# Splitting the second dense layer's weights in steps 5 to 8, and loading the value-bias rows and the mask on SyncE's queue

## The chip, the cores and the metric

The kernel runs on all 8 cores of one Trainium2 chip. Each core computes 128 of the 4 x 256 query rows (two cores share a batch element) from the same weights; no core talks to another. The time is that of the slowest core, in device microseconds. Everything is 32-bit data. TensorE is PE in the profile, its weight load PEld, VectorE DVE, ScalarE ACT, GpSimd POOL, and SyncE, which issues most DMAs, SP.

## What is computed

A gated cross-attention of 16 heads of 16 dims, then two cross-attention layers of 16 heads of 128 dims on the same context, each with one learned key and value (`bias_k`, `bias_v`) behind the 256 context rows, then a dense pair with gelu:

```
a = layer_norm(ctx); x = x + tanh(gate) * (softmax(mask(x Wq.T (a Wk.T).T / 4)) (a Wv.T)) Wo.T
for l in 1, 2:
    h = layer_norm(x)                                  # 128 rows a core, 256 wide
    q, k, v = h wq + bq, ctx wk + bk, ctx wv + bv      # 16 heads of 128
    k, v = concat(k, bias_k), concat(v, bias_v)        # 257 tokens
    x = x + softmax(q k.T / sqrt(128)) v wo + bo
h = layer_norm(x)
out = x + gelu(h w_fc1 + b_fc1) w_fc2 + b_fc2
```

## The kernel before, in words

Products that need full precision are done as three passes of a rounded format (fp32r): an operand is split into a high part (`H`, a cast) and a low part (`L`, the rest), and the passes are H by H, H by L and L by H. The weights are split on the chip. For the key and value weights ACT makes the high part (L738) and POOL the low part (L1113). For the output weights `wo` DVE makes the high part (`split_wo_hi`, L946) and POOL the low part (`split_wo_lo`, L1122). For the second dense layer, `w2`, it is DVE again (L1051) and POOL (L1161), in `W2_PARTS` = 4 parts of 128x512; `W2_AT` is the step of the first part.

After the gated layer the work goes in steps `p`, one for each pair of heads: steps 0 to 7 are the first layer, 8 to 15 the second. Four heads are a quad, `n = p // 2`, and weights are loaded by quad. In a step PE does the scores of pair `p`, the transposes of the weights of pair `p - 1`, a fill (a projection of keys or values of a later pair, from `STEP_FILL`), the query projection of pair `p + 2`, the output product of pair `p - 2` and the value product of pair `p - 1`. Value product `p` waits for `aL` of pair `p - 1`; output product `p` for its own `aL`.

DVE's order in a step is written out by hand: in the middle of a layer `aL` of pair `p - 2` (L939), the score maxima `nb` (L899), `qL` of the next pair (L931), then, after ACT's exponentials (L748), the reciprocal `rs` (L903) and the scaling of `pr` (L906), the `woH` cast of half a quad, the low part or bias addition of the fill (`v`, L915, for a value fill; `kL`, L922, for a key fill), and in steps 10 to 13 a `w2H` cast. In the last step of a layer the maxima come ahead of `aL`. `STEP_FILL` has one value fill each in steps 5 to 8, none in 9 to 11 and one key fill each in 12 and 13. The loop of the first layer runs on to `p` = 8 for its last outputs, and the one of the second layer begins with `p` = 8.

POOL's order in a step is: `woL` of the half quad, in steps 0 and 8 the sum `xb` (L1156), the low parts of the key and value weights that `SPLITS` puts in this step (two pieces in steps 5 and 6, none in 7, one in 8), in steps 10 to 13 the `w2L` part, and in odd steps two short writes of key biases (L1103).

SP issues the loads on one queue in an order written out by hand at first, then sorted by a key that stands for a step (`later`); some wait for the buffer to be released. `wo` has one raw buffer of two halves, so a half is loaded when the one before it has been split. `w1` and `w2` wait only for the residual after the gated layer (`x_add`). Between the first loads SP waits for `beta_done`, a difference that POOL makes of the two value-bias rows `bv_s` (L1130), and stores it in DRAM; the next loads, key quad 1 and value quad 0, stand behind that wait. POOL then waits for the mask and makes `maskb`, which DVE needs for the first gated maxima (L978). `bv_s` and the mask are loaded from ACT's queue, ahead of its first layer norm.

Of the kernel before, what the change touches and what calls it, by code (L numbers as in the profile page):

```python
# [46 lines left out]
QW = QUAD * HD  # L47
QUADS = LAYERS * HEADS // QUAD
BW, BCOPIES = P, 8
# [12 lines left out]
KSLOTS = 5  # L62
PT_SLOTS = 4
WSLOTS = 2
W2_AT, W2_PARTS = 10, 4


C_LN = 0
# [64 lines left out]
def build_program(nc, x_rows, x_t, ctx_rows, ctx_t, mask_rows, cols, ident_in, w0q, w0k, w0v, w0o,  # L133
                  wv, wk, wq, wo, bv_rows, out_rows, w1, w2, out):
    with ExitStack() as ctx:
# [13 lines left out]
        def ring_bank(item):  # L149
# [25 lines left out]
        bv_s, beta_s = sb("bv_s", [BPARTS, 2, BW]), sb("beta_s", [BPARTS, BW])  # L175
# [25 lines left out]
        mask8, maskb = sb("mask8", [P, SEQ], U8, gated), sb("maskb", [P, SEQ], F32, gated)  # L201
# [13 lines left out]
        d_mask, d_x, d_rows, d_w1, d_w2, d_out = [  # L215
            sem("d_" + n) for n in ("mask", "x", "rows", "w1", "w2", "out")]
# [4 lines left out]
        d_bv, d_rows_out = sem("d_bv"), sem("d_rows_out")  # L221
# [87 lines left out]
        def flat(ap):  # L309
            return ap.rearrange("p a b -> p (a b)")  # L310
# [4 lines left out]
        @block.sync  # L315
        def _(sp):
            def load_wv(n):
                if n >= 2:
                    sp.wait_ge(wv_hi[(n - 2) % WSLOTS], split_count(n - 2, 2))
                    sp.wait_ge(wv_lo[(n - 2) % WSLOTS], split_count(n - 2, 2))  # L320
                sp.dma_start(wv_raw[:, n % 2, :], wv[n]).then_inc(d_wv[n % 2], 16)

            def load_wk(n):
                if n >= 2:
                    sp.wait_ge(wk_hi[(n - 2) % WSLOTS], split_count(n - 2, 2))
                    sp.wait_ge(wk_lo[(n - 2) % WSLOTS], split_count(n - 2, 2))
                sp.dma_start(wk_raw[:, n % 2, :], wk[n]).then_inc(d_wk[n % 2], 16)

            def load_wk_pair(n, h):
                sp.dma_start(weight_half(K, quad_view(wk_raw[:, n, :]), h),  # L330
                             weight_half(K, quad_view(wk[n]), h)).then_inc(d_wk_pair[n][h], 16)

            def load_beta(n):
                if n >= BSLOTS:
                    sp.wait_ge(v_add, TT * (n - BSLOTS) + TT)
                if n == 0:
                    sp.wait_ge(d_rows_out, 16)
                src = beta_rows[0, n]
                sp.dma_start(beta[:, n % BSLOTS, :], bass.AP(tensor=src.tensor, offset=src.offset, ap=[
                    [QUADS * QW, BCOPIES], [0, P // BCOPIES], [1, QW]])).then_inc(d_beta[n % BSLOTS], 16)  # L340

            def load_wq(n):
                if n >= 2:
                    sp.wait_ge(q_mm, 2 * (n - 2) + 2)
                sp.dma_start(wq_raw[:, n % 2, :], wq[n]).then_inc(d_wq[n % 2], 16)

            def load_wo(n, h):
                if n >= 1:
                    sp.wait_ge(wo_hi, 2 * n + h - 1)
                    sp.wait_ge(wo_lo, 2 * n + h - 1)  # L350
                sp.dma_start(half(wo_raw, h), half(wo[n], h)).then_inc(d_wo[h], 16)


            def load_rows():
                sp.dma_start(flat(rows_b[:, :, :]), bass.AP(tensor=out_rows.tensor, offset=out_rows.offset,
                                                            ap=[[0, P], [1, (LAYERS + 1) * HID]])).then_inc(d_rows, 16)

            def load_w1():
                sp.wait_ge(x_add, 1)
                sp.dma_start(flat(w1_s[:, :, :]), w1).then_inc(d_w1, 16)  # L360

            def load_w2():
                sp.wait_ge(x_add, 1)
                sp.dma_start(flat(w2_s[:, :, :]), w2).then_inc(d_w2, 16)

            sp.dma_start(flat(c_rows[:, :, :]), ctx_rows).then_inc(d_crows, 16)
            sp.dma_start(x[:, :], x_rows).then_inc(d_x, 16)
            sp.dma_start(prm[:, :], cols).then_inc(d_prm, 16)
            sp.dma_start(flat(w0q_s[:, :, :]), w0q).then_inc(d_w0q, 16)
            sp.dma_start(flat(w0k_s[:, :, :]), w0k).then_inc(d_w0k, 16)  # L370
            sp.dma_start(flat(w0v_s[:, :, :]), w0v).then_inc(d_w0v, 16)
            load_wk_pair(0, 0)
            load_wk_pair(0, 1)
            sp.wait_ge(beta_done, 1)
            sp.dma_start(bass.AP(tensor=beta_rows.tensor, offset=beta_rows.offset, ap=[
                [BW, BPARTS], [QUADS * QW, BCOPIES], [1, BW]]),
                beta_s[:, :].unsqueeze(1).to_broadcast([BPARTS, BCOPIES, BW])).then_inc(d_rows_out, 16)
            load_wk_pair(1, 0)
            load_wk_pair(1, 1)
            load_wv(0)  # L380
            load_beta(0)
            load_wv(1)
            sp.dma_start(flat(w0o_s[:, :, :]), w0o).then_inc(d_w0o, 16)
            load_beta(1)

            done_at = {item[:2]: step for step in sorted(SPLITS) for item in SPLITS[step]}
            later = [(2 * (n - 1) + h, load_wo, n, h) for n in range(1, QUADS) for h in range(2)]
            for n in range(2, QUADS):
                later += [(done_at[V, n - 2], load_wv, n), (BETA_AT[n], load_beta, n),
                          (done_at[K, n - 2], load_wk, n), (2 * (n - 2) - 1, load_wq, n)]  # L390
            later += [(-8, load_wq, 0), (-6, load_wq, 1), (-5, load_wo, 0, 0), (-5, load_wo, 0, 1)]
            later += [(5, load_w2), (7, load_w1), (-4.5, load_rows)]
            for step, load, *quad in sorted(later, key=lambda entry: entry[0]):
                load(*quad)
            sp.wait_ge(f2_add, 1)
            sp.dma_start(out, res[:, :]).then_inc(d_out, 16)
            sp.wait_ge(d_out, 16)
# [306 lines left out]
        def _(act):  # L704
# [85 lines left out]

            act.wait_ge(consts, 2)
            load_table(ACT.Sqrt, 0)
            for i in range(2):
                act.dma_start(bv_s[:, i, :], bass.AP(tensor=bv_rows.tensor, offset=bv_rows.offset + i * QW, ap=[
                    [2 * QW, QUADS], [BW, QW // BW], [1, BW]])).then_inc(d_bv, 16)
            act.dma_start(mask8[:, :], mask_rows).then_inc(d_mask, 16)
            norm_deviation(0)
            load_table(ACT.Exp, 1)
            act.wait_ge(d_prm, 16)
# [29 lines left out]
            for l in range(LAYERS):  # L829
                first, last = l * LP, (l + 1) * LP - 1  # L830
# [25 lines left out]
            p = PAIRS - 1  # L856
# [20 lines left out]
        def _(dve):  # L877
# [140 lines left out]
            for l in range(LAYERS):  # L1018
                first, last = l * LP, (l + 1) * LP - 1
                if l == 0:  # L1020
                    dve.wait_ge(o0_mm, 1)
                    dve.scalar_tensor_tensor(x[:, :], o_ps[:, 0:HID], prm[:, C_GATE:C_GATE + 1], x[:, :],
                                             ALU.mult, ALU.add).then_inc(x_add, 1)
                else:
                    dve.wait_ge(o_mm, l * LP)
                    dve.wait_ge(xb_add, l)
                    dve.tensor_tensor(x[:, :], o_ps[:, 0:HID], xb[:, :], ALU.add).then_inc(x_add, 1)
                dve.wait_ge(x_add, l + 1)
                norm_stats([x[:, :]], TT + l)
                norm_root(l + 1, 1)  # L1030
                norm_scale(l + 1, [x[:, :]], [xn[:, :]])
                fill_lo(END_FILL[l]["output"] + END_FILL[l]["norm"])
                query_lo(first)
                fill_lo(END_FILL[l]["queries"])
                for p in range(first, min(last + 2, PAIRS - 2)):
                    if first + 2 <= p < last:
                        values_lo(p - 2)
                    if p <= last:
                        maxima(p)
                    if p < last:  # L1040
                        query_lo(p + 1)
                    if last <= p <= last + 1:
                        values_lo(p - 2)
                    if p <= last:
                        normalise(G0 + p)
                        split_wo_hi(p // 2, p % 2)
                    fill_lo(STEP_FILL[p] if p <= last else END_FILL[l + 1]["transposes"])
                    if W2_AT <= p < W2_AT + W2_PARTS:
                        i = p - W2_AT
                        dve.wait_ge(d_w2, 16)  # L1050
                        dve.tensor_copy(w2_part(w2H, i), w2_part(w2_s, i)).then_inc(w2_hi, 1)  # L1051
                    if p == last + 1:
                        values_lo(p - 1)
                        fill_lo(END_FILL[l + 1]["values"])

            p = PAIRS - 1
# [177 lines left out]
```

## Time and profile before

| what | before |
|---|---|
| median of 3 runs | 150.75 us (150.18 to 164.51) |
| the profiled execution | 150.23 us |
| its span, slowest core (all cores 146.7 to 148.4) | 148.4 us |
| granted TensorE clock, all cores | 1.00 |
| PE busy | 141.5 us (95%) |
| DVE busy | 102.7 us (69%) |
| ACT busy | 102.4 us (69%) |
| POOL busy | 72.4 us (49%) |
| moved by DMA | 23.69 MB, 160 GB/s over the span |
| chain that ended last | PE 56%, DVE 20%, issue 9%, ACT 8%, DMA 4% |
| loads of `bv_s` and mask on ACT's queue | 2 of 16 KB, 1 of 32 KB |

The busy times are of the slowest core. They are unions of intervals, so a PE that is busy all the time is one whose matmuls follow each other without a hole, not one at its peak. The span goes from the first to the last instruction; the execution's time has 1.8 us more around it.

### The profile page before, as it was taken

What the parts mean: (1) busy time and instruction counts of PE and PEld (TensorE: products, weight loads), DVE (VectorE), ACT (ScalarE), POOL (GpSimd) and SP (SyncE); (2) the same over time, 40 slices, a digit from 0 to 9 for tenths busy, and PEclk for the clock granted to TensorE, in tenths of its full rate; (3) what the DMA queues carried; (4) which work ended last, traced back from release to release, by engine and by line L of the source; (5) the groups of instructions that cost most, each with busy time, mean ns of one, the idle gap of its engine ahead of it and who ended that gap; (6) DMA issues with size and microseconds to landing.
All of it is one profiled execution on the core that took longest, in us unless ns stands there. A gap on an engine that the chain in (4) does not pass through costs nothing.

```text
span 148.4 us, 3289 instructions; the slowest of 8 cores (146.7 to 148.4 us)
## 1 busy us (share of the span) xinstructions
PE 141.5 (95%) x1084; PEld 128.2 (86%) x1084; DVE 102.7 (69%) x325; ACT 102.4 (69%) x276; POOL 72.4 (49%) x81
## 2 busy tenths in 40 slices
PE   6889999999999999999999999999999997999992
PEld 5787987777787999999899899999899996979992
DVE  0628758887666588867898757468888889943571
ACT  4448879977997568779967665757887765636550
POOL 3046785483693015666999920004869946300000
PEclk9999999999999999999999999999999999999999
DMA  4898998679996088387955973009753221000001
GB/s 116 171 284 203 226 294 242 253 213 332 189 321 211 4 157 199 96 242 213 298 187 151 316 231 116 4 0 351 202 175 131 71 71 47 28 0 0 4 0 35
DMA packets 9745, 23.69 MB, mean 160 GB/s; under 512 B 1088, under 2 KB 2816, under 8 KB 9472
## 3 DMA queue, kind: packets, MB, share of 16 engines
q1 hardware_dynamic: 9504, 23.41, 54.5%
q8 instruction: 9, 0.15, 0.4%
q10 hardware_dynamic: 224, 0.07, 0.2%
q14 instruction: 8, 0.07, 0.2%
HBM read 23.21 MB, written 0.26 MB: 158 GB/s over the span
## 4 chain that ended last, share of the span: by engine, by line
PE 56%; DVE 20%; issue 9%; ACT 8%; DMA 4%; SPq 1%; ACTq 0%; DVEq 0%
PE ring L445 7%; PE ring L266 6%; ACT pr L748 6%; PE ring L268 6%; PE ring L267 6%; PE a_ps L607 6%; DVE pr L906 5%; PE pt_ps L515 4%; DMA w0q_s<-w0q 4%; PE ring L691 3%; DVE nb L899 3%; DVE s L978 2%; PE o_ps L266 2%; PE o_ps L268 2%; PE o_ps L267 2%
## 5 line engine op out<-in xcount | busy, mean ns | idle before, releaser
L1122 POOL TENSOR_TENSOR woL<-wo_raw,woH 128x512 fp32r<-128x512 f32 x15 | 19.5, 1303 | 37.5 <-DVE woH L946 37.5
L1113 POOL TENSOR_TENSOR wvL<-wv_raw,wvH 128x512 fp32r<-128x512 f32 x16 | 20.4, 1285 | 6.2 <-ACT wvH L738 6.2
L1113 POOL TENSOR_TENSOR wkL<-wk_raw,wkH 128x512 fp32r<-128x512 f32 x16 | 20.3, 1288 | 4.6 <-ACT wkH L738 4.6
L906 DVE TENSOR_SCALAR_CACHE_REDUCE pr<-pr,rs 128x256 f32<-128x256 f32 x48 | 21.1, 477 | 0.8
L748 ACT ACTIVATE pr<-sc,nb 128x257 f32<-128x257 f32 x32 | 14.9, 475 | 6.1 <-DVE nb L899 5.8
L266 PE MATMUL ring<-ctxH,wkH 128*128 128x256 f32 x64 | 19.1, 299 | 0.0
L756 ACT ACTIVATE pt<-pt_ps 128x512 f32<-128x512 f32 x24 | 14.2, 592 | 5.4 <-PE pt_ps L515 5.4
L268 PE MATMUL ring<-ctxH,wkL 128*128 128x256 f32 x64 | 17.8, 279 | 0.0
L267 PE MATMUL ring<-ctxL,wkH 128*128 128x256 f32 x64 | 17.8, 278 | 0.0
L445 PE MATMUL ring<-hT,wq_raw 128*128 128x128 f32 x128 | 16.9, 275 | 0.0
L607 PE MATMUL a_ps<-pt,v 128*128 128x128 f32 x120 | 16.0, 276 | 0.8 <-DVE aL L939 0.8
L922 DVE SCALAR_TENSOR_TENSOR kL<-ring,kH 128x512 fp32r<-128x512 f32 x16 | 11.0, 688 | 8.2 <-ACT kH L763 8.2
L445 PEld LDWEIGHTS ring<-hT,wq_raw 128*128 128x128 f32 x128 | 15.8, 191 | 0.3
L607 PEld LDWEIGHTS a_ps<-pt,v 128*128 128x128 f32 x120 | 14.6, 191 | 1.4 <-issue 1.4
L515 PE MATMUL pt_ps<-ident,pr 128*128 128x128 f32 x96 | 15.1, 279 | 0.7 <-DVE pr L906 0.2
L783 ACT ACTIVATE aH<-a_ps,prm 128x128 fp32r<-128x128 f32 x30 | 9.4, 366 | 7.0 <-PE a_ps L607 6.9
L266 PE MATMUL ring<-wvH,ctxH 128*128 128x512 f32 x32 | 13.8, 431 | 0.0
L515 PEld LDWEIGHTS pt_ps<-ident,pr 128*128 128x128 f32 x96 | 10.6, 141 | 3.5 <-DVE pr L906 2.7
L903 DVE RECIPROCAL rs<-sm 128x2 f32<-128x2 f32 x24 | 4.0, 166 | 13.0 <-ACT pr L748 12.9
L267 PE MATMUL ring<-wvL,ctxH 128*128 128x512 f32 x32 | 12.6, 395 | 0.0
L268 PE MATMUL ring<-wvH,ctxL 128*128 128x512 f32 x32 | 12.6, 395 | 0.0
L266 PEld LDWEIGHTS ring<-ctxH,wkH 128*128 128x128 f32 x64 | 12.0, 188 | 0.2
(132 smaller groups left out, 377.6 us busy)
## 6 DMA issues: line engine op xcount, KB each, us to landing
wv_raw<-wv SPq DMA_DIRECT2D x8, 512.0 KB, 7.7
wq_raw<-wq SPq DMA_DIRECT2D x8, 512.0 KB, 6.5
wo_raw<-wo SPq DMA_DIRECT2D x16, 256.0 KB, 4.7
wk_raw<-wk SPq DMA_DIRECT2D x6, 512.0 KB, 7.6
beta<-beta_rows SPq DMA_DIRECT2D x8, 256.0 KB
w_s<-w SPq DMA_DIRECT2D x2, 1024.0 KB, 8.7
wk_raw<-wk SPq DMA_DIRECT2D x4, 256.0 KB, 6.8
w0o_s<-w0o SPq DMA_DIRECT2D x1, 512.0 KB, 11.0
```

The lines of the kernel that those rows point to most:

```text
L266: pe.matmul(dst, lhs[0], rhs[0], start=first, stop=False)
L267: pe.matmul(dst, lhs[0], rhs[1], start=False, stop=False)
L268: return pe.matmul(dst, lhs[1], rhs[0], start=False, stop=last)
L445: mm = pe.matmul(dst[:, h * P:(h + 1) * P], wq_raw[:, n % 2, c:c + HD], hT[:, kt, :], start=kt == 0, stop=kt == KT - 1)
L515: mm = pe.transpose(pt_ps[:, c:c + P], pr[:, s % 2, h, tt * P:(tt + 1) * P], ident[:, :])
L607: mm = pe.matmul(heads_bank(p, h), v[:, n % VSLOTS, tt, hh * HD:(hh + 1) * HD], pt[:, (G0 + p) % PT_SLOTS, (h * TT + tt) * P:(h * TT + tt ...
L748: e = act.activation(pr[:, s % 2, h, 0:width], src[:, h, 0:width], ACT.Exp, bias=nb[:, s % 2, h:h + 1], scale=scale, accum_out=sm[:, s % 2 ...
L756: act.activation(pt[:, s % PT_SLOTS, :], pt_ps[:, :], ACT.Copy).then_inc(pt_cp, 1)
L906: t = dve.tensor_scalar(pr[:, s % 2, h, 0:SEQ], pr[:, s % 2, h, 0:SEQ], rs[:, s % 2, h:h + 1], None, ALU.mult, ALU.add, accum_out=told[:, ...
L922: dve.scalar_tensor_tensor(kL[:, n % KSLOTS, hh:hh + 2, 0:SEQ], ring_bank((K, p))[:, :].rearrange("p (h t) -> p h t", h=2), SCALE, as_f32( ...
L1113: pool.tensor_tensor(weight_half(kind, lo[:, n % WSLOTS], h), weight_half(kind, quad_view(raw[:, n % 2, :]), h), as_f32(weight_half(kind, ...
L1122: pool.tensor_tensor(half(flat(woL[:, n % 2]), h), half(wo_raw[:, :], h), as_f32(half(flat(woH[:, n % 2]), h)), ALU.subtract).then_inc(wo_ ...
```

## The change

`W2_AT` goes from 10 to 5, so the four `w2H` casts of DVE and the four `w2L` subtractions of POOL are done in steps 5, 6, 7 and 8. The added condition `p <= last` keeps the first layer's loop, which also runs through `p` = 8, from doing the part of step 8 a second time. The load of `w2` gets the sort key 1.5 in place of 5: it is issued behind `beta` of quad 5 and ahead of the first half of `wo` of quad 2. The two loads of the value-bias rows and the load of the mask go from ACT's queue to SP's, between `w0k` and `w0v`.

```diff
--- before.py
+++ after.py
@@ -62,7 +62,7 @@
 KSLOTS = 5
 PT_SLOTS = 4
 WSLOTS = 2
-W2_AT, W2_PARTS = 10, 4
+W2_AT, W2_PARTS = 5, 4
 
 
 C_LN = 0
@@ -368,6 +368,10 @@
             sp.dma_start(prm[:, :], cols).then_inc(d_prm, 16)
             sp.dma_start(flat(w0q_s[:, :, :]), w0q).then_inc(d_w0q, 16)
             sp.dma_start(flat(w0k_s[:, :, :]), w0k).then_inc(d_w0k, 16)
+            for i in range(2):
+                sp.dma_start(bv_s[:, i, :], bass.AP(tensor=bv_rows.tensor, offset=bv_rows.offset + i * QW, ap=[
+                    [2 * QW, QUADS], [BW, QW // BW], [1, BW]])).then_inc(d_bv, 16)
+            sp.dma_start(mask8[:, :], mask_rows).then_inc(d_mask, 16)
             sp.dma_start(flat(w0v_s[:, :, :]), w0v).then_inc(d_w0v, 16)
             load_wk_pair(0, 0)
             load_wk_pair(0, 1)
@@ -389,7 +393,7 @@
                 later += [(done_at[V, n - 2], load_wv, n), (BETA_AT[n], load_beta, n),
                           (done_at[K, n - 2], load_wk, n), (2 * (n - 2) - 1, load_wq, n)]
             later += [(-8, load_wq, 0), (-6, load_wq, 1), (-5, load_wo, 0, 0), (-5, load_wo, 0, 1)]
-            later += [(5, load_w2), (7, load_w1), (-4.5, load_rows)]
+            later += [(1.5, load_w2), (7, load_w1), (-4.5, load_rows)]
             for step, load, *quad in sorted(later, key=lambda entry: entry[0]):
                 load(*quad)
             sp.wait_ge(f2_add, 1)
@@ -790,10 +794,6 @@
 
             act.wait_ge(consts, 2)
             load_table(ACT.Sqrt, 0)
-            for i in range(2):
-                act.dma_start(bv_s[:, i, :], bass.AP(tensor=bv_rows.tensor, offset=bv_rows.offset + i * QW, ap=[
-                    [2 * QW, QUADS], [BW, QW // BW], [1, BW]])).then_inc(d_bv, 16)
-            act.dma_start(mask8[:, :], mask_rows).then_inc(d_mask, 16)
             norm_deviation(0)
             load_table(ACT.Exp, 1)
             act.wait_ge(d_prm, 16)
@@ -1045,7 +1045,7 @@
                         normalise(G0 + p)
                         split_wo_hi(p // 2, p % 2)
                     fill_lo(STEP_FILL[p] if p <= last else END_FILL[l + 1]["transposes"])
-                    if W2_AT <= p < W2_AT + W2_PARTS:
+                    if p <= last and W2_AT <= p < W2_AT + W2_PARTS:
                         i = p - W2_AT
                         dve.wait_ge(d_w2, 16)
                         dve.tensor_copy(w2_part(w2H, i), w2_part(w2_s, i)).then_inc(w2_hi, 1)
```

## Rows read from the trace of the kernel before

**Rows 1.** Busy time by stage (us, each engine, PEclk, DMA share, GB/s).

```profile
70.00:82.00 12.00, 12.00 (x91) 11.18 (x90) 10.26 (x32) 9.48 (x29) 11.61 (x13) 1.00 0.68 213
...
109.00:127.00 18.00, 17.11 (x142) 16.31 (x141) 16.08 (x49) 12.13 (x38) 12.87 (x10) 1.00 0.31 105
```

**Rows 2.** Timeline of DVE, steps 4 to 7: start us, us, instruction [idle before, releaser].

```profile
71.45 0.77 DVE L946 CAST woH<-wo_raw 128x512 fp32r<-128x512 f32 x1
72.14 0.60 DVE L939 SCALAR_TENSOR_TENSOR aL<-a_ps,prm,aH 128x128 fp32r<-128x128 f32 x2
72.66 0.68 DVE L899 TENSOR_REDUCE nb<-sc 128x2 f32<-128x514 f32 x1
...
74.43 0.17 DVE L903 RECIPROCAL rs<-sm 128x2 f32<-128x2 f32 x1 [0.57 <-ACT pr L748]
...
75.44 0.99 DVE L946 CAST woH<-wo_raw 128x512 fp32r<-128x512 f32 x1
76.35 0.68 DVE L915 TENSOR_TENSOR v<-ring,beta 128x512 f32<-128x512 f32 x1
76.95 0.59 DVE L939 SCALAR_TENSOR_TENSOR aL<-a_ps,prm,aH 128x128 fp32r<-128x128 f32 x2
...
81.25 0.68 DVE L899 TENSOR_REDUCE nb<-sc 128x2 f32<-128x514 f32 x1
...
83.42 0.17 DVE L903 RECIPROCAL rs<-sm 128x2 f32<-128x2 f32 x1 [0.98 <-ACT pr L748]
...
85.41 0.59 DVE L939 SCALAR_TENSOR_TENSOR aL<-a_ps,prm,aH 128x128 fp32r<-128x128 f32 x2
```

**Rows 3.** Timeline of POOL, steps 4 and 5.

```profile
73.64 2.51 POOL L1113 TENSOR_TENSOR wkL<-wk_raw,wkH 128x512 fp32r<-128x512 f32 x2
76.51 1.30 POOL L1122 TENSOR_TENSOR woL<-wo_raw,woH 128x512 fp32r<-128x512 f32 x1 [0.36 <-DVE woH L946]
...
80.25 0.21 POOL L1103 TENSOR_SCALAR kH<-kbH 128x8 fp32r<-128x8 f32 x1
```

**Rows 4.** Timeline of PE, the last transposes and value products of layer one.

```profile
84.57 0.66 PE L515 MATMUL pt_ps<-ident,pr 128*128 128x128 f32 x4
...
86.48 1.05 PE L607 MATMUL a_ps<-pt,v 128*128 128x128 f32 x8
```

**Rows 5.** Timeline of DVE, steps 8, 10, 13 and 14.

```profile
101.95 0.69 DVE L915 TENSOR_TENSOR v<-ring,beta 128x512 f32<-128x512 f32 x1
...
109.30 0.42 DVE L1051 CAST w2H<-w_s 128x512 fp32r<-128x512 f32 x1
...
123.66 1.13 DVE L1051 CAST w2H<-w_s 128x512 fp32r<-128x512 f32 x1
...
125.32 0.59 DVE L939 SCALAR_TENSOR_TENSOR aL<-a_ps,prm,aH 128x128 fp32r<-128x128 f32 x2
```

**Rows 6.** Timeline of POOL, steps 8 and 13.

```profile
102.11 1.27 POOL L1122 TENSOR_TENSOR woL<-wo_raw,woH 128x512 fp32r<-128x512 f32 x1 [15.86 <-DVE woH L946]
...
123.22 1.29 POOL L1122 TENSOR_TENSOR woL<-wo_raw,woH 128x512 fp32r<-128x512 f32 x1 [2.36 <-DVE woH L946]
```

**Rows 7.** Timeline of PE, the value products in step 14.

```profile
126.05 1.13 PE L607 MATMUL a_ps<-pt,v 128*128 128x128 f32 x8 [0.80 <-DVE aL L939]
```

**Rows 8.** DMA: the issue between 64 and 65.5; rate in 0.3 us slices of 96:108.

```profile
wo_raw<-wo SPq DMA_DIRECT2D x1, 256.0 KB, 5.6
...
GB/s 0 0 0 0 0 0 0 0 0 0 0 0 0 0 109 96 232 300 410 423 533 328 410 437 437 437 437 437 219 14 96 150 294 362 280 171 102 89 48 27
```

**Rows 9.** Timeline of the start: ACT's queue, POOL, PE and DVE.

```profile
1.07 1.33 ACTq L794 DMA_DIRECT2D bv_s<-bv_rows  x1
...
7.21 0.44 POOL L1130 TENSOR_TENSOR beta_s<-bv_s 32x128 f32<-32x128 f32 x1 [4.78 <-DMA bv_s<-bv_rows]
...
7.86 2.05 PE L486 MATMUL ring<-xt,w0q_s 128*128 128x128 f32 x8 [0.40 <-DMA w0q_s<-w0q]
...
12.63 0.42 DVE L978 CUSTOM_DVE_ANT_0 s<-sc,maskb 128x256 f32<-128x256 f32 x1
```

## The prediction

> **What bounds the kernel now.** I read the busy time of stages first. Between 70 and 82 us (steps 4 to 7, in the first layer) PE is busy for the whole stretch, and between 109 and 127 us (steps 10 to 14) for 17.1 of 18 us, with DVE at 16.1; the granted clock is 1.00 in both [rows 1]. So PE sets the pace wherever its inputs are ready, and DVE is next in line, close behind. The only large hole of PE after the start is in the second of these stretches: it idles for 0.80 us before the value products at 126.05, released by DVE's `aL` [rows 7]; it could have gone on at 125.25.
>
> Then I read DVE's timeline, to see what a step of DVE is made of. Before step 5 there is no slack on DVE: from the score maxima `nb` of step 5 (72.66) it waits only for ACT's exponentials, 1.77 us from `nb` to the reciprocal `rs` (74.43), another 1.01 to the cast `woH` (75.44); then come the value addition `v` (0.60 until `aL`), `aL` (0.52, from 72.14 to 72.66), and the next `nb` [rows 2]. Whatever is put into this loop delays the next softmax.
>
> Last I set DVE's casts beside POOL. A 128x512 cast takes 0.42 us when POOL is idle (109.30) but 1.13 at 123.66 [rows 5]. POOL's `woL` runs from 123.22 for 1.29, to 124.51 [rows 6], and the cast ends at 124.79, 0.28 later. In step 5 `woH` needs 0.99 (75.44 to 76.43) [rows 2]; POOL's pair of `wkL` ends at 73.64 + 2.51 = 76.15 [rows 3], again 0.28 earlier. So a cast that meets a POOL subtraction ends 0.28 us after that subtraction, and the next DVE instruction starts 0.08 before that end (76.35). POOL's `woL` in turn starts 0.08 after the end of `woH` (76.43, 76.51).
>
> **The change, part by part.** *The w2 splits.* Four casts (L1051) and four POOL subtractions (L1161, 1.28 us each, as the other 128x512 pieces) leave steps 10 to 13 and go to steps 5 to 8. In all of 5 to 8 a value fill is queued between `woH` and the new cast. So the cast asks 0.60 us after `woH`, when `woL` is already running: all four new casts are late ones. In the old place steps 10 and 11 had nothing in between, and the cast was over before `woL` began.
>
> Step 5: `v` at 76.35, the cast asks at 76.95, `woL` runs until 76.51 + 1.30 = 77.81, the cast ends at 78.09, `aL` starts at 78.01 instead of 76.95, `nb` of step 6 at 78.53, `rs` at 80.30 [rows 2, 3].
>
> Step 6: `woH` asks at 81.31. POOL now does two `wkL` (78.09 to 80.60) and the moved `w2L` (to 81.88), so `woH` ends at 82.16 and `v` starts at 82.08. Two short key-bias writes (first 0.21 [rows 3]) follow on POOL, `woL` from about 82.5 to 83.78. The new cast asks at 82.68, ends at 84.06, and `nb` of step 7 starts at 83.98, not 81.25. `rs`: 85.75, where it was 83.42 [rows 2].
>
> Step 7: `woH` asks at 86.76. POOL does two `wvL` (84.06 to 86.57) and `w2L` (to 87.85); `woH` ends at 88.13, `v` runs 88.05 to 88.65, `woL` 88.21 to 89.50, the cast ends at 89.78 and `aL` of step 6 starts at 89.70, not 85.41 [rows 2].
>
> What is late next is PE: transposes of step 7 start 1.15 after `rs` (83.42 to 84.57 [rows 2, 4]), and the last value products of the layer need that `aL`; they start 0.73 after it, as at 126.05 after 125.32 [rows 5, 7]. So they go from 86.48 [rows 4] to 90.43: **+3.95**. Behind them queue both output products, the layer norm and the whole second layer. With casts of 0.34 (0.42 less the overlap of 0.08) the two of steps 5 and 6 would cost step 7 about 0.3, since its `nb` to `rs` takes 2.17 and not 1.77, so 0.40 are in hand: that is the lower bound.
>
> The Trainium skill (page "SBUF — State Buffer", section "SBUF: two separate sides") says that the port pair shared by VectorE and GpSimd is locked for a whole instruction by whoever starts first, and the other waits it out. The trace agrees, with the two ends 0.28 us behind POOL's. A plain stretching to 1.05 per cast, without the two waits of `woH` for `w2L`, would give +3.2 in place of +3.95.
>
> *Second layer.* Step 8 has `v` at 101.95 and `woL` from 102.11 to 103.38: the cast ends at 103.66 and `nb` of step 9 slips by 1.03 [rows 5, 6]. POOL still has the output-bias sum (half a piece, by area an estimated 0.64), one `wkL` and `w2L` to do, until about 106.9; step 9's `woH` asks at 105.33 + 1.03 = 106.36 by the same loop and loses 0.4 more: DVE +1.4. Step 10 gets back 0.34, so step 11's softmax, and PE's transposes of it, slip by 1.43 - 0.34 = 1.1. From there PE runs without a hole, as the late casts of steps 12 and 13 no longer delay `aL`: it is ready for the value products at 125.25 + 1.1 = 126.35. Against 126.05 this is **+0.3**: the hole of 0.80 is closed, and step 8 spends more than that. Bounds: -0.8 if step 8's cast is hidden, +0.6 if all of the 1.4 stays.
>
> *The w2 load.* By its new sort key 1.5 it is issued behind the beta of quad 5 and ahead of `wo` of quad 2, first half, which was issued at 64.51 and landed 5.6 us later, at 70.1 [rows 8]. DVE asks for it at 71.45 [rows 2]: 1.35 us of slack. The first-layer loads share one queue, and 1.05 MB at 437 GB/s, the steady rate of the w1 load [rows 8], is 2.4 us; at the stage's mean of 213 GB/s [rows 1] it is 4.9. So that half lands at 72.5 to 75.0. At 72.5, POOL's pieces of step 4 are done, the cast needs 0.34 and `aL` starts at 72.9 instead of 72.14: +0.8; at 75.0, +3.3; nothing if w2 slips through the gaps. Near the lower end, since the w1 row is the same transfer in size: **+1.0**. It adds fully, since step 5 has no slack on DVE. Queued behind the waiting `woH`: `aL` of step 3 and the maxima of step 5.
>
> The Trainium skill (page "DMA: Bandwidth & Descriptors", section "Queues, rings and completion order") says that each DMA engine consumes its ring in order. If so, the half waits for all of w2 (+0.8 or more); if it could pass, the term is 0. No row before shows such a pair.
>
> *The start.* Three issues (two of `bv`, the first 1.33 us long) leave ACT's queue, where nothing waited, and go to SP ahead of `w0v`. Good: 64 KB less beside `w0q`, for which PE waits until 7.86. Bad: POOL's `beta_s`, which waited for `bv` until 7.21, now has `bv` behind `w0q` (in at about 7.8) and `w0k` (256 KB, 1.2 us at 213 GB/s), so from about 9, and SP's own wait on `beta_s` holds back key quad 1 and value quad 0 as long. The mask has time, the first masked maxima run at 12.63 [rows 9]. At 213 GB/s 64 KB are 0.3 us. From -0.3 to +1.8 (the whole delay); I take **0**, since `w0v` and the first two key halves, 768 KB or 3.6 us of transfer, are queued ahead and cover the delay. Without that cover ACT's splits of key quad 1 are late next.
>
> Sum against the profiled execution (150.23 us, span 148.4, which is 1.8 around it): 150.2 + 3.95 + 0.3 + 1.0 + 0 = 155.45, so **155.5**. The median of the three runs shown is 150.75, 0.5 higher; the sum stays on the profiled one.
>
> **Rivals.** *Half of the blocks are missed.* Two meetings are close: in step 6 the cast asks within 0.2 us of `woL`'s start, in step 7 `woH` within 0.2 of `w2L`'s. Whoever comes first goes first. Each miss gives back about 1: 153.5 to 154.5.
>
> *Not slower: the casts are cheap.* If the cast runs at 0.34 beside POOL, the first layer loses 0.3, the second gains 0.80 - 0.34 = 0.46, the load costs 0 to 0.8: 150.0 to 150.8. It decides where casts in steps 5 to 8 stay under 0.5 us. Against it: 1.13 and 0.99 in the rows. *A true gain* is bounded: the hole of 0.80 and 0.3 at the start give 149.1, so over 2% faster has no place in these rows.
>
> *The load decides.* If `wo` lands at 75.0, the load costs 3.3 in place of 1.0 and the sum is 157.8.
>
> *The change doesn't bite in the first layer,* as PE has slack: it would need DVE to be ahead of PE, which rows 2 deny.
>
> **Numbers.** Forecast 0.55; half missed 0.2; cheap casts or a small gain 0.17; load 0.08. Range 151.0 to 157.4, which takes in the missed blocks and most of the load. About 2% is what a measurement of this kernel can tell from no change: slower means above 153.5. From nearly all of the forecast, half of the half-missed and the load: slower 0.68; same 0.28; faster 0.04, for what I have overlooked.
>
> **What would show it.** Right: four L1051 casts of some 1 us, `woH` of steps 6 and 7 near 0.9 and 1.4; PE waiting for DVE before the outputs and value products of steps 5 to 7; DVE idle on a DMA ahead of `woH` in step 4; no hole before the value products of step 13. Wrong: casts near 0.4, `wo` landing before 71.4, or key quad 1 late at the start by more than 1 us.

## The result, and the profile after

The changed kernel takes 160.03 us (median of 4 runs, 158.79 to 169.55) where the kernel before, beside it, takes 151.05: a ratio of 1.0588 [1.0437, 1.0738]. It is slower by about 9 us, on the forecast side, but beyond the range, which ended at 157.4. The profiled execution took 158.79 us and its slowest core has a span of 157.0 us, 8.6 more than before. Executions in which the cores of a die ran at a granted clock near 0.83, or which took over 1.5% more than the fastest of their kernel, are left out of every ratio; where only one or two remain, as in three of the experiments below, a time is given without an interval.

| what | before | after |
|---|---|---|
| profiled execution | 150.23 us | 158.79 us |
| span of the slowest core (all cores) | 148.4 (146.7 to 148.4) | 157.0 (153.8 to 157.0) |
| PE busy | 141.5 us (95%) | 144.8 us (92%) |
| DVE, ACT, POOL busy | 102.7, 102.4, 72.4 us | 104.4, 102.5, 72.4 us |
| chain that ended last | PE 56%, DMA 4% | PE 37%, DMA 21% |

The page of the kernel after: the rows of its 40 slices (3.9 us each), then the chain that ended last.

```profile
PE   6999999989999999999299897999789999999993
...
PEclk9999999999999999999857999999999999999999
...
PE 37%; DMA 21%; DVE 20%; issue 8%; ACT 6%; SPq 5%; POOL 1%; DVEq 0%; ACTq 0%
DMA wk_raw<-wk 8%; DMA wo_raw<-wo 8%; ACT pr L752 6%; PE ring L449 5%; DVE pr L906 4%; PE a_ps L611 4%; PE ring L266 4%; PE ring L268 4%; PE ring L267 4%; DVE nb L899 3%; DMA beta_rows<-beta_s 3%; PE pt_ps L519 3%; DVE woH L946 2%; PE ring L695 2%; DMA bv_s<-bv_rows 2%
```

PE, which had one hole of 0.80 us after the start, now has a slice at 2 tenths, and the granted clock falls behind it. The same stages as [rows 1], with one between them (window, length, busy time of PE, PEld, DVE, ACT and POOL, PEclk, DMA share, GB/s):

```profile
70.00:82.00 12.00, 9.06 (x57) 8.50 (x56) 5.70 (x20) 5.75 (x20) 6.91 (x9) 0.80 0.70 242
82.00:98.00 16.00, 14.02 (x93) 12.70 (x93) 13.03 (x31) 9.37 (x24) 13.14 (x12) 0.93 0.43 133
109.00:127.00 18.00, 16.72 (x141) 15.98 (x140) 15.16 (x51) 13.95 (x43) 12.39 (x11) 1.00 0.52 185
```

DVE's timeline of the kernel after in steps 4 to 7, the answer to [rows 2] (ACT's and PE's lines are 4 higher than before, the w2H cast is still L1051):

```profile
77.17 0.43 DVE L946 CAST woH<-wo_raw 128x512 fp32r<-128x512 f32 x1 [4.94 <-DMA wo_raw<-wo]
...
78.04 0.68 DVE L899 TENSOR_REDUCE nb<-sc 128x2 f32<-128x514 f32 x1
...
80.82 0.87 DVE L946 CAST woH<-wo_raw 128x512 fp32r<-128x512 f32 x1
81.61 0.68 DVE L915 TENSOR_TENSOR v<-ring,beta 128x512 f32<-128x512 f32 x1
82.21 1.12 DVE L1051 CAST w2H<-w_s 128x512 fp32r<-128x512 f32 x1
83.26 0.60 DVE L939 SCALAR_TENSOR_TENSOR aL<-a_ps,prm,aH 128x128 fp32r<-128x128 f32 x2
83.78 0.68 DVE L899 TENSOR_REDUCE nb<-sc 128x2 f32<-128x514 f32 x1
...
86.55 0.70 DVE L946 CAST woH<-wo_raw 128x512 fp32r<-128x512 f32 x1
...
87.76 1.22 DVE L1051 CAST w2H<-w_s 128x512 fp32r<-128x512 f32 x1
88.91 0.68 DVE L899 TENSOR_REDUCE nb<-sc 128x2 f32<-128x514 f32 x1
...
91.68 1.19 DVE L946 CAST woH<-wo_raw 128x512 fp32r<-128x512 f32 x1
...
93.39 1.12 DVE L1051 CAST w2H<-w_s 128x512 fp32r<-128x512 f32 x1
94.44 0.60 DVE L939 SCALAR_TENSOR_TENSOR aL<-a_ps,prm,aH 128x128 fp32r<-128x128 f32 x2
```

Two costs stand here, one behind the other. DVE waits 4.94 us for the first half of `wo` of quad 2: the maxima of step 5 are at 78.04, before at 72.66 [rows 2], so +5.38, of which 0.69 was there already at the maxima of step 4 (68.54 before, 69.23 after). From those maxima to `aL` of pair 6 it then takes 16.40 us (78.04 to 94.44) where it took 12.75 (72.66 to 85.41): three casts of 1.1 to 1.2 us, and `woH` of steps 6 and 7 at 0.70 and 1.19.

POOL over the same steps, beside [rows 3]: it has next to no gap in steps 5 and 6, and the `woH` of 91.68 ends 0.28 us behind the `w2L` of 91.32 (to 92.59).

```profile
81.77 1.28 POOL L1122 TENSOR_TENSOR woL<-wo_raw,woH 128x512 fp32r<-128x512 f32 x1 [0.36 <-DVE woH L946]
83.00 2.72 POOL L1113 TENSOR_TENSOR wkL<-wk_raw,wkH 128x512 fp32r<-128x512 f32 x2
85.68 1.27 POOL L1161 TENSOR_TENSOR w2L<-w_s,w2H 128x512 fp32r<-128x512 f32 x1
...
88.66 2.69 POOL L1113 TENSOR_TENSOR wvL<-wv_raw,wvH 128x512 fp32r<-128x512 f32 x2
91.32 1.27 POOL L1161 TENSOR_TENSOR w2L<-w_s,w2H 128x512 fp32r<-128x512 f32 x1
```

PE after, in the same steps, and step 14's value products, which answer to [rows 7]:

```profile
78.17 0.58 PE L266 MATMUL o_ps<-woH,aH 128*128 128x256 f32 x1 [2.94 <-DVE aL L939]
...
95.18 1.02 PE L611 MATMUL a_ps<-pt,v 128*128 128x128 f32 x7 [1.29 <-DVE aL L939]
...
134.78 1.05 PE L611 MATMUL a_ps<-pt,v 128*128 128x128 f32 x8
```

The last value products of layer one go from 86.48 [rows 4] to 95.18, +8.70; that is 5.38 and 3.32 more. Behind them little happens. The maxima of step 8 are 8.77 later (98.82 before, 107.59 after), the value products of step 14, now without a hole ahead of them, 8.73 (126.05 to 134.78), the end 8.6.

### The profile page after: what moved, and what is told of

It reads as the page before. It is cut to its first block, busy times and chain, and to the rows that moved or that the text cites. A ratio compares the mean times of both kernels' runs of the same rounds, so it can differ in the third digit from the quotient of the medians.

```text
span 157.0 us, 3289 instructions; the slowest of 8 cores (153.8 to 157.0 us)
## 1 busy us (share of the span) xinstructions
PE 144.8 (92%) x1084; PEld 131.1 (84%) x1084; DVE 104.4 (66%) x325; ACT 102.5 (65%) x276; POOL 72.4 (46%) x81
## 4 chain that ended last, share of the span: by engine, by line
PE 37%; DMA 21%; DVE 20%; issue 8%; ACT 6%; SPq 5%; POOL 1%; DVEq 0%; ACTq 0%
DMA wk_raw<-wk 8%; DMA wo_raw<-wo 8%; ACT pr L752 6%; PE ring L449 5%; DVE pr L906 4%; PE a_ps L611 4%; PE ring L266 4%; PE ring L268 4%; PE ring L267 4%; DVE nb L899 3%; DMA beta_rows<-beta_s 3%; PE pt_ps L519 3%; DVE woH L946 2%; PE ring L695 2%; DMA bv_s<-bv_rows 2%
## 5 line engine op out<-in xcount | busy, mean ns | idle before, releaser
L611 PE MATMUL a_ps<-pt,v 128*128 128x128 f32 x120 | 16.9, 286 | 1.3 <-DVE aL L939 1.3
L611 PEld LDWEIGHTS a_ps<-pt,v 128*128 128x128 f32 x120 | 15.5, 200 | 1.8 <-issue 1.7
L787 ACT ACTIVATE aH<-a_ps,prm 128x128 fp32r<-128x128 f32 x30 | 9.4, 365 | 10.9 <-PE a_ps L611 10.8
L519 PE MATMUL pt_ps<-ident,pr 128*128 128x128 f32 x96 | 15.6, 286 | 0.9 <-DVE pr L906 0.7
L519 PEld LDWEIGHTS pt_ps<-ident,pr 128*128 128x128 f32 x96 | 10.8, 144 | 4.0 <-DVE pr L906 3.7
L266 PE MATMUL ring<-wvH,ctxH 128*128 128x512 f32 x32 | 14.1, 441 | 0.0
L266 PE MATMUL o_ps<-woH,aH 128*128 128x256 f32 x30 | 9.8, 327 | 3.6 <-DVE aL L939 3.6
## 6 DMA issues: line engine op xcount, KB each, us to landing
w_s<-w SPq DMA_DIRECT2D x2, 1024.0 KB, 10.0
```

The lines of the kernel that those rows point to most:

```text
L266: pe.matmul(dst, lhs[0], rhs[0], start=first, stop=False)
L519: mm = pe.transpose(pt_ps[:, c:c + P], pr[:, s % 2, h, tt * P:(tt + 1) * P], ident[:, :])
L611: mm = pe.matmul(heads_bank(p, h), v[:, n % VSLOTS, tt, hh * HD:(hh + 1) * HD], pt[:, (G0 + p) % PT_SLOTS, (h * TT + tt) * P:(h * TT + tt ...
```

## The experiments

The theory: the loss is the sum of a load that stands wrong and of the casts that meet POOL's subtractions, and the start costs nothing. The rivals: one of them makes the other, the start matters, or the traffic of `w2` costs wherever it stands. The first three runs make one part of the change alone, on the kernel before.

**The start alone.** The loads of `bv_s` and of the mask as in the change's second and third diff pieces, nothing else.

> The kernel before with the value-bias rows and the mask on SyncE's queue between the gated key and value weights, and nothing else. Theory A: the first masked maxima come within 1 us of before, early or late, and the time is within 0.5 of the kernel before. Theory C (the start is the source of the excess): 0.7 to 1.5 slower, with ACT's splits of the first key quads waiting for a DMA and the gated stage ending later by as much.

Ratio 1.0009 [0.9976, 1.0043]: no cost shows. `bv_s` does land later, as forecast: POOL's `beta_s` starts at 7.2 us before, at 7.9 in the kernel after and at 8.4 in this run (medians of the eight cores). The chain that ended last goes through `bv_s`, `beta_rows` and a key load in this run too (DMA 14%), and yet it takes the time of before. So of the 33 us of DMA in the chain of the kernel after, the 20.8 us of these three are no loss; the 11.9 us of `wo` are where to look.

**The load alone.**

```diff
-            later += [(5, load_w2), (7, load_w1), (-4.5, load_rows)]
+            later += [(1.5, load_w2), (7, load_w1), (-4.5, load_rows)]
```

> The kernel before with one edit: the w2 load gets the sort key 1.5, so it stands ahead of wo of quad 2. Splits stay in steps 10 to 13, the start is unchanged. Theory A (the load is the mis-sized term): DVE waits for a DMA ahead of woH in step 4, by some 4 to 5 us as in the changed kernel; PE had about 1.1 us in hand there, so the time is 3 to 4 above the kernel before, 153.3 to 154.3, and PE has a hole of about 3 us with a lower granted clock behind it. Theory B (the load costs about 1, as predicted, and the excess comes from the casts together with the clock): DVE's wait is under 1.5 us and the time within 0.5 of the kernel before. Theory C (the start delays all loads, and so this one): no wait for a DMA in step 4, since the start is as before.

Ratio 1.0339 [1.0265, 1.0413], by which the load costs 5.1 us. DVE's timeline on core 4, a row of step 4 and the maxima of step 5, which come 9.13 us after those of step 4 (70.34) where they took 4.12 before (68.54 to 72.66):

```profile
78.61 0.43 DVE L946 CAST woH<-wo_raw 128x512 fp32r<-128x512 f32 x1 [5.28 <-DMA wo_raw<-wo]
79.47 0.68 DVE L899 TENSOR_REDUCE nb<-sc 128x2 f32<-128x514 f32 x1
```

Five of the eight cores wait 4.7 to 5.3 us there, the other three 2.6 to 3.5. Theory A has the mechanism and not the time: it said 153.3 to 154.3 us, and the four executions took 155.15 to 157.20. One line of the load order costs more than the whole of the splits.

**The casts alone.** In place of `w2` the splits read `rows_b`, which is there early; the load stays in its old place.

```diff
-W2_AT, W2_PARTS = 10, 4
+W2_AT, W2_PARTS = 5, 4
...
-                        dve.wait_ge(d_w2, 16)
-                        dve.tensor_copy(w2_part(w2H, i), w2_part(w2_s, i)).then_inc(w2_hi, 1)
+                        dve.wait_ge(d_rows, 16)
+                        dve.tensor_copy(w2_part(w2H, i), rows_b[:, 0:2, :]).then_inc(w2_hi, 1)
...
```

> The kernel before with the four w2H casts and w2L subtractions in steps 5 to 8; they read the output-bias rows, which lie in SBUF long before, in place of w2 (so the second dense product is left out of the result: its split weights are those of other data), and the w2 load keeps its old place. Theory A: the casts are late ones, 1.0 to 1.2 us each, woH of steps 6 and 7 wait for w2L, and the last value products of the first layer come 3.3 to 4.0 late; the second layer gives back about 0.2: 153.3 to 154.3. If casts were merely stretched and woH didn't wait, 152.5. Theory B (the casts are the whole loss): 157 or more. If the casts are hidden: 150 to 150.8.

Ratio 1.022 [1.014, 1.0299], so the casts cost 3.3 us. They take 1.14, 1.22, 1.12 and 1.12 us, and `nb` of step 5 to `aL` of pair 6 takes 16.55 us (73.76 to 90.31 on core 7). The three parts add up: 3.4%, 2.2% and 0.1% make 5.7% of the change's 5.9%. The intervals reach 0.3 to 0.8 points to either side of the parts and 1.5 of the change, so a small share for the rival in which one makes the other isn't excluded by this sum.

**Order on DVE or room on POOL?** In the change, the cast goes ahead of the fill, so that it asks before `woL` has begun.

```diff
-                    fill_lo(STEP_FILL[p] if p <= last else END_FILL[l + 1]["transposes"])
                     if p <= last and W2_AT <= p < W2_AT + W2_PARTS:
                         i = p - W2_AT
                         dve.wait_ge(d_w2, 16)
                         dve.tensor_copy(w2_part(w2H, i), w2_part(w2_s, i)).then_inc(w2_hi, 1)
+                    fill_lo(STEP_FILL[p] if p <= last else END_FILL[l + 1]["transposes"])
```

> The changed kernel with the w2H cast ahead of the fill instead of behind it, so that it follows woH directly, before woL has begun. Theory A (a late cast waits for POOL's woL): the casts of steps 5 to 8 take 0.4 to 0.5 us, the first layer ends 1.8 to 3 earlier than in the changed kernel, and the time falls from 158.8 to 156 to 157; the wait for wo in step 4 stays. Rival (the cost of the moved splits lies in POOL's added w2L, or in the load alone): casts stay near 1 or the time stays above 158.

My theory missed: 159.13 us, ratio 1.0532 [1.0462, 1.0603] to before, which gains under one us on the change where I expected two to three. DVE on core 4:

```profile
82.54 0.41 DVE L1050 CAST w2H<-w_s 128x512 fp32r<-128x512 f32 x1
...
86.77 1.34 DVE L946 CAST woH<-wo_raw 128x512 fp32r<-128x512 f32 x1
88.03 0.41 DVE L1050 CAST w2H<-w_s 128x512 fp32r<-128x512 f32 x1
...
91.73 0.75 DVE L946 CAST woH<-wo_raw 128x512 fp32r<-128x512 f32 x1
92.41 1.51 DVE L1050 CAST w2H<-w_s 128x512 fp32r<-128x512 f32 x1
```

The casts of steps 5 and 6 are short, as expected, but the waiting moves: step 6's `woH` now meets the `w2L` of step 5 (86.53 to 87.82), step 7's cast that of step 6 (92.17 to 93.65). With a `woL`, two pieces of keys or values and a `w2L` POOL has about 5.2 us of work in a step that takes about five, so DVE met a piece of it in both orders. Two runs further on take POOL's third piece away.

**Why is a half of `wo` so late?** `w2` is 1 MB a core (the profile's row has 1024.0 KB; the 512 KB in the first expectation below are wrong). Its bytes explain 2.4 us at the rate I had taken, the half came 7 us late. In the queue `w2` follows the value-bias rows of quad 5, which are read in packets of 2 KB. The halves of `wo` (256 KB over 128 partitions) come in packets of 2 KB too, so the packet size alone does not set those rows apart. The next run keeps the change's place for `w2` and moves the rows away.

```diff
-BETA_AT = {2: -7, 3: -5.2, 4: -1, 5: 1, 6: 6, 7: 8}
+BETA_AT = {2: -7, 3: -5.2, 4: -1, 5: 3.5, 6: 6, 7: 8}
...
```

> The kernel before with the w2 load at the change's place (sort key 1.5) and with the load of the value-bias rows of quad 5, which stood right ahead of it on SP's queue, moved behind the loads of step 3 (sort key 3.5 instead of 1). Splits stay where they were. Tells apart why the first half of wo of quad 2 lands 7 to 9 us late when the bytes of w2 are worth 2.4 us. Theory A (the slow 2-KB reads of the value-bias rows just ahead hold w2 and then wo on some of the 16 engines): wo lands by about 73 us, DVE's wait for it in step 4 falls from about 5 us to 0.5 to 1.5 us, time about 1 us above before. Theory B (w2 itself, 512 KB read by all cores at once, is slow wherever it stands): the wait stays at 4 to 5 us and the time at about 155.5 to 156.5 us.

155.16 us, ratio 1.024 [1.0169, 1.0312]. The place is right and the time is not. These are rows of the loads issued in a window: first in the kernel after (core 4; `w2` issued at 62.44, the half of `wo` at 65.21), median us from issue to landing at the end.

```profile
w_s<-w SPq DMA_DIRECT2D x1, 1024.0 KB, 14.0
beta<-beta_rows SPq DMA_DIRECT2D x1, 256.0 KB
...
wo_raw<-wo SPq DMA_DIRECT2D x1, 256.0 KB, 11.9
```

Then with the bias rows moved (core 4; `w2` issued at 60.81, the half of quad 2 at 64.24, and at 73.79, right behind the bias rows, the first half of quad 3):

```profile
w_s<-w SPq DMA_DIRECT2D x1, 1024.0 KB, 9.2
...
wo_raw<-wo SPq DMA_DIRECT2D x1, 256.0 KB, 6.7
...
wo_raw<-wo SPq DMA_DIRECT2D x1, 256.0 KB, 9.2
```

Without the bias rows ahead, `w2` lands 9.2 us after its issue in place of 14.0 (on all cores 7.5 to 9.8 in place of 11.7 to 14.4), and the half behind it takes 6.7 in place of 11.9 and 5.6 before [rows 8]. DVE's wait in step 4 is 0.5 us at most on every core. But the half that now stands behind the bias rows takes 9.2 us where it took 3.9 before, and step 6's `woH` waits for it instead:

```profile
83.05 0.43 DVE L946 CAST woH<-wo_raw 128x512 fp32r<-128x512 f32 x1 [2.99 <-DMA wo_raw<-wo]
```

So the lateness follows the bias rows, which were harmless only as long as nothing large stood between them and a half that is wanted at once. The packets in the trace show where the time goes: `w2` is 128 packets of 8 KB, and in the kernel after (core 4) 64 of them start between 65.6 and 69.5 us, the other 64 between 71.4 and 75.0, and at most 10 are in flight at once, as on every other core. With the bias rows moved, all 128 start between 64.1 and 69.4, with up to 21 in flight (17 to 21 on all cores). So one half of `w2` comes behind the other. With the load alone 10 or 11 are in flight at most on the five cores that waited 4.7 to 5.3 us, and 14 on the two that waited least. Why the bias rows do this is not shown: their access pattern begins with 8 copies (`BCOPIES`) and that of `w2` with 128 partitions, so it may be that they occupy eight of the 16 engines alone, but the trace doesn't name a packet's engine and no run changes `BCOPIES`.

The next two move `w2` and leave the bias rows: ahead of them (key 0.9, behind the first half of quad 1), and behind the half of quad 2 (key 2).

```diff
-            later += [(5, load_w2), (7, load_w1), (-4.5, load_rows)]
+            later += [(0.9, load_w2), (7, load_w1), (-4.5, load_rows)]
```

> The kernel before with the w2 load at sort key 0.9: behind the first half of wo of quad 1, ahead of its second half, the query weights of quad 3 and the value-bias rows of quad 5. Theory A (only the place behind the slow bias rows and ahead of a half that is wanted at once is bad): w2 lands by about 62 us, wo of quad 2 on time, no wait of DVE over 0.5 us in steps 2 to 5, time within 0.5 us of before. Theory B (w2 delays whatever stands behind it by 5 us or more): the second half of wo of quad 1 or the next loads land 5 us or more late, and a wait of 1 us or more shows in steps 2 to 4; time 152 us or more.

> The kernel before with the w2 load at sort key 2: one place further than the change puts it, behind the first half of wo of quad 2 and the value weights of quad 6. Theory A (what costs is that the half that is wanted at 71.5 us stands behind w2): DVE's wait in step 4 is gone, the second half of wo of quad 2 (wanted at about 75.4 us, issued at about 71 us) waits 0 to 2 us, time 150.5 to 152.5 us. Theory B (the traffic of w2 in this stretch costs wherever it stands): a wait of 3 us or more moves to step 5, time 154 us or more.

Early: ratio 0.9999 [0.9955, 1.0044], the time of theory A. But that ratio is of six executions (150.3 to 151.7 us); three more, with no core at a granted clock under 0.98, took 153.3 to 154.2 and are not in it, and the nine together have a mean of 151.9 against 151.1 before. No compared execution of before was above 152.1, so in this place the load is hidden in most executions and not in all. The other signs of theory A failed: `w2` lands between 63.3 and 69.3 on the eight cores (56.26 + 9.1 = 65.4 on core 6) and not by 62, and in the profiled execution, one of the three, five cores waited over 0.5 us for `wo` in steps 2 to 4, core 5 longest, 3.12 us in step 2. Behind: one execution could be compared, 152.53 us, against a median of 151.54. Cores 1 and 4, at full clock, waited 1.8 us in step 4 and 1.4 in step 5, so theory A's range for step 5 holds, though the wait in step 4 isn't gone. Neither place costs what the change's does. The waits row of core 1 (total, times, longest):

```profile
DVE woH L946 <- DMA wo_raw<-wo: 3.2, 2, 1.8
```

**The casts again, with the load out of the way.** Three versions of the change have `w2` at key 0.9. The first has the change's splits. In the others POOL's `w2L` stays in steps 10 to 13, with the cast behind the fill in one and ahead of it in the other.

```diff
-                    if W2_AT <= p < W2_AT + W2_PARTS:
-                        i = p - W2_AT
+                    if 10 <= p < 10 + W2_PARTS:
+                        i = p - 10
                         pool.wait_ge(w2_hi, i + 1)
```

> The change with the w2 load at sort key 0.9, where the kernel before with the load at that place took the time of before. Theory A (the change's price is the sum of a load that stands wrong, worth about 5 us, and of the shared casts, worth about 3.3 us): only the casts remain, about 154 to 155 us, ratio to before 1.018 to 1.030; no wait of DVE over 2 us for wo in step 4. Theory B (the two amplify each other, so that the stretch is paid for either way): 156.5 us or more. Theory C (the hole behind the load is what makes the casts collide): 152 us or less.

> The change with the load at sort key 0.9 and POOL's w2L subtractions left in steps 10 to 13, the w2H casts late behind the fill as in the change. With the other three it separates the order on DVE from the third piece on POOL. Theory A (both matter: the late cast meets woL whatever POOL does next, the woH of the next step no longer meets w2L): casts of 1.1 us, woH of 0.7 us, about 151.5 to 153 us, between the runs with both and with neither. Theory B (the third piece alone is the price): within 0.5 us of the run with the cast ahead of the fill. Theory C (the late cast alone is the price): within 0.5 us of the run with the splits whole, about 154.5 us.

> The change with the load at sort key 0.9, the w2H cast ahead of the fill, and POOL's w2L subtractions left in steps 10 to 13 as before (only the DVE casts are in steps 5 to 8). Theory A (the price of the early splits is POOL's third piece, which the next woH meets): casts of 0.4 us and woH of steps 6 and 7 at 0.7 us or less, time 149.8 to 151.5 us. Theory B (DVE's own extra 0.4 us a step is the price): 152 us or more with casts of 0.4 us.

The splits whole: one comparable execution, 154.54 us, against 150.77 to 151.68 of before; the load's 5 us are gone and the casts' 3 remain. The profiled execution took 156.96 us, which would be theory B's, but there only core 4 is long (155.2, the others 151.0 to 152.2), and it is 3 us late already at the maxima of step 0 (55.24, the others 51.10 to 52.28), ahead of every moved split. Late cast with `w2L` away: 156.04 us, 1.0277 [1.0163, 1.0391], above my 151.5 to 153. But the early load shows in it: the slowest core, 5, waited 3.53 and 0.83 us for `wo` and has a span of 154.3, where cores 3, 4 and 6, without such waits, have 149.6 to 150.4. Cast first with `w2L` away: ratio 0.9988 [0.9949, 1.0027], the time of before, from six executions; a seventh took 153.45 us.

To keep the load out, I compare `nb` of step 5 to `aL` of pair 6, on one core each that has no wait for `wo` between:

| cast | `w2L` of POOL | nb of step 5 | aL of pair 6 | between |
|---|---|---|---|---|
| none (kernel before) | none | 72.66 | 85.41 | 12.75 |
| behind the fill | in steps 5, 6 | 72.31 | 88.85 | 16.54 |
| ahead of the fill | in steps 5, 6 | 78.92 | 94.44 | 15.52 |
| behind the fill | steps 10 to 13 | 72.18 | 87.59 | 15.41 |
| ahead of the fill | steps 10 to 13 | 71.61 | 85.07 | 13.46 |

Three casts by themselves cost 0.7 us, the third piece on POOL adds 1.1 to 2.1, the late order 1.0 to 2.0. In the last row DVE's `woH` and casts (core 0) look so:

```profile
75.31 0.41 DVE L1050 CAST w2H<-w_s 128x512 fp32r<-128x512 f32 x1
...
79.54 0.43 DVE L946 CAST woH<-wo_raw 128x512 fp32r<-128x512 f32 x1
79.89 0.41 DVE L1050 CAST w2H<-w_s 128x512 fp32r<-128x512 f32 x1
...
83.59 0.62 DVE L946 CAST woH<-wo_raw 128x512 fp32r<-128x512 f32 x1
84.14 0.41 DVE L1050 CAST w2H<-w_s 128x512 fp32r<-128x512 f32 x1
```

The Trainium skill (page "SBUF — State Buffer", section "SBUF: two separate sides") calls the shared port pair an exclusive lock held for a whole instruction; the trace agrees, since the same cast takes 0.41 us ahead of POOL's piece and 1.1 to 1.5 when it meets one.

**A version that beats both.** The kernel before, with its splits and loads where they were, and only the cast ahead of the fill, in steps 12 and 13; then the same with the splits in steps 9 to 12.

> The kernel before with one edit: in steps 12 and 13 (the only steps of steps 10 to 13 that have a fill) the w2H cast stands ahead of the fill's low parts instead of behind them. The cast shares its time with POOL's woL where it stands late. Theory A (the layer-2 casts cost the late shared cast of about 1 us, and the hole of 0.80 ahead of the 126.05 matmul comes from it): the casts of steps 12 and 13 take about 0.4 us, the hole closes, and the time falls by 0.5 to 1.0 us (ratio 0.993 to 0.997). Theory B (POOL's occupancy sets the block, as it did in the change with the cast ahead of the fill): the block moves to the next step's woH and the time stays within 0.3 us.

> A version meant to beat both: the kernel before, its load place kept, with the w2 parts in steps 9 to 12 (W2_AT = 9) and the w2H cast ahead of the fill. Three of the four steps have no fill, POOL has at most three pieces of 1.3 us in any of them. Theory A (a cast costs nothing where it comes ahead of POOL's woL and POOL has time left): casts of 0.4 us, no hole ahead of the last output products, ratio to before 0.985 to 0.993. Theory B (a third piece on POOL in step 9 stretches the woH of step 10): ratio 0.995 or above.

The first has a ratio of 0.9917 [0.9876, 0.9959] and is about 1.2 us faster than before, a little more than theory A's 0.5 to 1.0, with an interval that reaches it. Its casts in steps 12 and 13 are short and step 14's value products have no hole ahead of them (core 6; compare 1.13 in [rows 5] and 0.80 in [rows 7]):

```profile
119.36 0.41 DVE L1050 CAST w2H<-w_s 128x512 fp32r<-128x512 f32 x1
...
123.92 0.42 DVE L1050 CAST w2H<-w_s 128x512 fp32r<-128x512 f32 x1
```

```profile
126.66 1.05 PE L607 MATMUL a_ps<-pt,v 128*128 128x128 f32 x8
```

The second had two comparable executions, 151.02 and 150.68, against 150.77 to 151.68 before. That is theory B's range and not theory A's gain of 0.7 to 1.5%. All its casts took 0.41 or 0.42 us and no hole stands ahead of step 14's value products; `woH` of step 10 took 0.68 where it took 0.42 before, so POOL's third piece in step 9 is met. Why the closed hole doesn't show in the time stays open with two executions.

## Why the prediction missed

- **The w2 load, +1.0: this step failed.** The mechanism was right (`w2` stands ahead of a half that DVE wants at once), the place was right (DVE idle on a DMA ahead of `woH` in step 4), and the term was mis-sized: 4.7 us in the changed kernel (5.38 less the 0.69 from ahead of step 4), 5.1 with the load alone. I let the half land "at 72.5 to 75.0", near the lower end, by the rate of the `w1` load in an empty stretch [rows 8]. It landed at 65.21 + 11.9 = 77.1. What was missed is what stands ahead of `w2`: the bias rows, which the prediction names and gives no price. Even my upper bound, 4.9 us of transfer at the mean rate of the stage, left them out. The rival "the load decides" had the mechanism and put the time at 157.8, with a chance of 0.08.
- **The ring rule held.** In the kernel after, `w2` lands at 62.44 + 14.0 = 76.4 and the half issued behind it at 77.1; with the bias rows moved, at 70.0 and 70.9. The Trainium skill (page "DMA: Bandwidth & Descriptors", section "Queues, rings and completion order") has each engine consume its ring in order; the trace agrees, the half comes 0.7 to 0.9 us behind `w2` both times. The term of 0 was out. The prediction says that no row before shows such a pair, but its trace does: in the kernel before, `w2` was issued at 78.75 and a half of `wo` behind it at 82.19, and they landed at 89.5 and 90.2.

```profile
w_s<-w SPq DMA_DIRECT2D x1, 1024.0 KB, 10.8
...
wo_raw<-wo SPq DMA_DIRECT2D x1, 256.0 KB, 8.0
```

These rows alone would have raised the term little: 10.8 us behind an issue at 61.7 (62.44 less 0.7) puts `w2` at about 72.5, an estimate from them, and the half near 73.2. No bias rows stand right ahead of `w2` there.

- **The first layer's casts, +3.95: measured +3.3.** All three casts were late ones of 1.1 to 1.2 us, as forecast, and `woH` met `w2L` in step 6 (0.70, forecast 0.9) and in step 7 (1.19, forecast 1.4), each 0.2 shorter than forecast. From maxima to maxima, and from the last maxima to `aL` of pair 6, the three steps lost 0.93, 1.35 and 1.37 (5.74, 5.13 and 5.53 us, before 4.81, 3.78 and 4.16) where 1.06, 1.67 and 1.56 were forecast. No meeting was missed, so the rival "half missed" falls, and so does "casts are cheap".
- **The second layer, +0.3: measured about -0.2.** Step 8's cast took 1.12 us and PE idled 1.13 before the scores at 114.15; the hole of 0.80 before step 14's value products closed. Against the maxima of step 8 PE was ready for these products 0.76 us late, where 1.1 was forecast. From the maxima of step 8 to the end it took 49.41 us (157.0 - 107.59) where it took 49.58 (148.4 - 98.82).
- **The start, 0: right, and by its mechanism.** The edit alone has a ratio of 1.0009. `beta_s` moved by 0.6 us in the kernel after and by 1.1 in the run of the start alone, not by the whole 1.8, and ACT's split of key quad 1 starts 0.6 later (14.1 before, 14.7 in both, medians of the cores). The cover held: the maxima of step 0 come at 50.97 before and 51.10 after, again by the median.

By these sizes the sum would have been 150.2 + 0.7 + 4.7 + 3.3 - 0.2 = 158.7, against 158.79 profiled, with 0.7 for the difference that the two profiled cores have already ahead of the first step (maxima of step 0 at 51.91 and 52.56); it lies within the spread of the cores at that point, 50.27 to 51.91 before and 50.72 to 52.56 after, whose medians are 0.1 apart. That the sum misses by 3.3 and not by the load's 3.7 is chance: the casts and the second layer were forecast 1.1 too long, and this 0.7 took part of that back.

## What to carry to other kernels

Price a moved load by the moment at which the transfer behind it is wanted, and by what stands ahead of it in the queue, not by its bytes at the best rate of the trace: here 1 MB took 9 us in one place and 14 in the next. Where DVE casts what POOL then subtracts, put the cast ahead of the work that gives POOL time to start, and count POOL's pieces per step; with POOL full, both orders collided here.

## What the hardware showed that I had not expected

The bias rows, 256 KB, held up what followed them far beyond their size: a half of `wo` 1.7 us behind them took 9.2 us in place of 3.9, `w2` right behind them 14.0 in place of 9.2. In the kernel before, a half issued 3.4 us behind them took 5.6 [rows 8].

The granted clock fell behind the hole that the wait made. Windows of 2 us of the kernel after, core 4:

```profile
76.00:78.00 2.00, 0.00 (x0) 0.00 (x0) 0.83 (x3) 0.00 (x0) 0.32 (x1) 0.83 0.61 240
78.00:80.00 2.00, 1.83 (x8) 1.83 (x9) 1.40 (x5) 1.25 (x6) 2.00 (x2) 0.50 0.53 213
...
82.00:84.00 2.00, 2.00 (x10) 1.90 (x10) 2.00 (x5) 1.51 (x4) 2.00 (x2) 0.50 0.69 141
84.00:86.00 2.00, 2.00 (x14) 1.78 (x13) 1.39 (x5) 1.33 (x5) 2.00 (x3) 0.96 0.68 208
```

PE did nothing from 76 to 78 and then ran at 0.50, the lower level of 1.2 GHz, until about 84. With the load alone, four cores fell to 0.50 behind holes of PE of 2.7 to 3.2 us, while core 4 with one of 3.27 stayed at 1.00, so a hole of this kind does not always bring it. It cost little here: `nb` of step 5 to `aL` of pair 6 took 16.40 us on core 4 and 16.42 on core 5 of the same execution, which stayed at 1.00; DVE set the pace.
